# Spreading the attention messages in eight VectorE instructions instead of two

## What was changed

The spreading of a step was one instruction for each of the two fp16 parts, over all eight batches (2,080 elements per partition). It becomes one instruction for each pair of batches and part (520 elements per partition), batches outermost. The inputs, the output and the semaphore after the last instruction stay.

```diff
-                        for part in range(2):
-                            last = vec.tensor_tensor(M[:, h, :, part * HIV:(part + 1) * HIV].rearrange("p r (t f) -> p r t f", f=VAL),
-                                                     vh[:, :, part, :].unsqueeze(2).to_broadcast([P, BC, NHI, VAL]),
-                                                     Hm[:, :, :].rearrange("p r (t f) -> p r t f", f=VAL), ALU.mult)
+                        for r in range(0, BC, 2):
+                            for part in range(2):
+                                last = vec.tensor_tensor(M[:, h, r:r + 2, part * HIV:(part + 1) * HIV].rearrange("p r (t f) -> p r t f", f=VAL),
+                                                         vh[:, r:r + 2, part, :].unsqueeze(2).to_broadcast([P, 2, NHI, VAL]),
+                                                         Hm[:, r:r + 2, :].rearrange("p r (t f) -> p r t f", f=VAL), ALU.mult)
                         last.then_inc(spread_ready, 1)
```

## The computation

```python
h = (x_flat @ W_gat).reshape(M, HEADS, NUM_EXPERTS)          # 4 heads, 4 values each
a_src = (h * att_src).sum(-1)
a_dst = (h * att_dst).sum(-1)
e = leaky_relu(a_src[src] + a_dst[dst], negative_slope=0.2)  # src, dst: edges and self loops
ee = exp(e - segment_max(e, dst)[dst])
denom = segment_sum(ee, dst)
agg = segment_sum(h[src] * (ee / denom[dst])[:, :, None], dst)
```

## The kernel as it stood

| what | us |
|---|---|
| time, median of 3 runs | 2793.38 (2790.39 to 2793.63) |
| the profiled execution, its own time | 2787.8 |
| its span in the profile | 2785.8 |
| GpSimd busy in indirect loads (line 685, 848 of them) | 846.1 |
| GpSimd idle ahead of them | 282.7 |
| VectorE busy in the spreading (line 1558, 212 instructions) | 253.8 |
| TensorE busy in `add_up` (line 1027) | 792.0 |
| TensorE idle ahead of it | 165.0 |

### Its profile

How to read it: one execution, slowest core, us unless ns; L and a number is a source line. 1 busy time by engine, 2 the same in 40 slices (tenths; PEclk the granted TensorE clock), 3 DMA queues, 4 the chain that set the end, 5 groups by cost and what they waited for, 6 DMA issues and landing times. The chain is left out here.

```text
span 2785.8 us, 77477 instructions
## 1 busy us (share of the span) xinstructions
PE 2447.3 (88%) x26176; PEld 2076.6 (75%) x26176; DVE 2175.0 (78%) x6940; ACT 1660.6 (60%) x2310; POOL 1067.4 (38%) x1388
## 2 busy tenths in 40 slices
PE   3769999999999993888888888888888759999999
PEld 2559999999999992777777777777777636666666
DVE  6868888888888875888888888888888775556556
ACT  2534444444444444777777777777777645555554
POOL 0012222222222213777777777777777400000000
PEclk9889999999999995999999999999999979999999
DMA  5300000000000004211211211111111120000000
GB/s 148 133 10 24 24 24 24 24 24 24 24 24 25 24 27 127 36 33 35 35 32 36 36 32 36 35 33 36 32 36 32 21 68 15 15 8 15 14 9 17
DMA packets 112470, 97.61 MB, mean 35 GB/s; under 512 B 41851, under 2 KB 96027, under 8 KB 112315
## 3 DMA queue, kind: packets, MB, share of 16 engines
q1 hardware_dynamic: 83675, 85.14, 10.3%
q0 software_dynamic: 28768, 12.15, 4.4%
HBM read 79.84 MB, written 23.76 MB: 37 GB/s over the span
## 5 line engine op out<-in xcount | busy, mean ns | idle before, releaser
L685 POOL DMA_INDIRECT rows<-att_table,istage x848 | 846.1, 998 | 282.7 <-issue 282.4
L1027 PE MATMUL PS<-M,S 128*128 128x260 f16 x6784 | 792.0, 277 | 165.0 <-DVE M L1558 165.0
L1027 PEld LDWEIGHTS PS<-M,S 128*128 128x128 f16 x6784 | 658.0, 98 | 279.9 <-issue 173.0
L746 ACT CAST C<-PS 128x392 f16<-128x392 f32 x800 | 402.7, 503 | 463.4 <-PE PS L951 463.4
L959 PE MATMUL PS<-XR,C 128*128 128x257 f16 x2499 | 603.6, 278 | 0.0
L960 PE MATMUL PS<-XR,C 128*128 128x256 f16 x2499 | 590.1, 272 | 0.0
L798 ACT ACTIVATE ST<-lob,minus_node 128x1024 f16<-128x1024 f16 x432 | 460.0, 1135 | 4.2 <-DMA lob<-lo_rows 4.2
L951 PE MATMUL PS<-OHC,Sl 128*128 128x98 f16 x3200 | 421.0, 266 | 2.2 <-DVE OHC L1340 2.2
L803 ACT ACTIVATE ST<-ST 128x4096 f16<-128x4096 f16 x108 | 390.7, 3617 | 0.1
L1338 DVE TENSOR_TENSOR Sl<-iota_four,low 128x512 f16<-128x512 f16 x800 | 337.1, 421 | 30.9 <-DVE xnb L1387 11.5
L951 PEld LDWEIGHTS PS<-OHC,Sl 128*128 128x128 f16 x3200 | 312.6, 115 | 13.4 <-issue 2.5
(11 more groups left out here) (309 smaller groups left out, 2410.0 us busy)
## 6 DMA issues: line engine op xcount, KB each, us to landing
lob<-lo_rows SPq DMA_DIRECT2D x108, 256.0 KB
rows<-att_table,istage POOLq DMA_INDIRECT x848
xin<-x_pad SPq DMA_DIRECT2D x50, 128.0 KB, 2.0
x_next<-xnew SPq DMA_DIRECT2D x50, 128.0 KB, 1.7
XR<-x_next SPq DMA_DIRECT2D x7, 896.0 KB, 11.2
x_pad<-in_x_dram SPq DMA_DIRECT2D x1, 6250.0 KB
out_dram<-XR SPq DMA_DIRECT2D x12, 512.0 KB
W_see<-in_L_ffn_W_dram SPq DMA_DIRECT2D x100, 56.0 KB, 1.8
```

Of the source, the lines that this page charges most:

```text
L685: pool.indirect_dma_start(rows[:, h, k, :], None, atable, bass.IndirectOffsetOnAxis(ap=istage[:, h * BC + k:h * BC + k + 1], axis=0)).then ...
L746: nc.scalar.copy(C[:, h, :, k * CPS * WN:(k + 1) * CPS * WN].rearrange("p a (w r) -> p w a r", r=WN), PS[:, k % 2, 0:CPS * KW].rearrange(" ...
L1027: last = nc.tensor.matmul(PS[:, j, 0:HIV], S[:, h, r, j * P:(j + 1) * P], M[:, h, r, part * HIV:(part + 1) * HIV], start=False, stop=False ...
```

## A guess before measuring

GpSimd's indirect loads were taken as the attention stage's bound; 106 steps at 0.03 us gave 3 us, or 17 us with boundaries 0.02 us closer. The forecast was 2788 us, 5 us faster, range 2770 to 2808 us.

## On the chip

About level: a run takes 0.21% less time than it did.

The changed kernel takes 2784.91 us (median of 19 runs, 2778.89 to 2787.72), the kernel before 2790.39 us over as many runs: a ratio of 0.9979 (95% interval 0.9971 to 0.9986), 5.5 us or 0.2% faster.

The account below looks back on a forecast made before the run.

Parts of the forecast that it names:

- GpSimd's indirect loads bound the stage, and VectorE's own time has slack: Attention stage: 848 loads busy 846.1 us, waiting for no other engine; VectorE waits 1.21 us a step for gathered rows.
- A load is held until the VectorE instruction then running ends: Load beginning 0.86 us into the spreading takes 1.20 us, the next 0.94 us; 0.26 us read as holding by VectorE's instruction.
- In the step the held load loses 0.13 us and the next one about 0.1 us, instead of 0.26 us for the first alone: Held load waits for the third boundary at 1.02 us; the next, starting at 2.24 us, falls inside: 0.23 us together.
- 106 steps alike at 0.03 us, so 3 us: Holds of GpSimd's loads fall from 0.26 to 0.23 us a step, over all 106 steps: 3 us.
- a lean towards closer boundaries: Spreading with boundaries 0.02 us closer: holds sum to 0.10 us a step, and the gain is 17 us.
- 28 us is the most that the change can give back: GpSimd's load inside the spreading: its 0.26 us hold, removed in all 106 steps, gives at most 28 us.
- Slower by 28 us if each boundary cost 0.38 us: Spreading at 0.38 us start to start: both loads wait about 0.26 us, 2821 us; slower by over 0.2%: chance 0.25.

## Looking back

### Why the prediction was right in its time and wrong in where it comes from

The main cause of the measured 5.5 us (2790.39 to 2784.91 us): in seven of the 106 steps a load of GpSimd that begins 0.31 us into VectorE's spreading took 1.75 us, because it was held until the first 2,080-element instruction ended; with 520-element instructions it meets a boundary and takes the 0.94 us of an undisturbed load. These seven steps became 4.48 us shorter in all, of the 5.6 us by which the whole row of loads became shorter. In the other steps the gain is nearly given back within the same step: one load's hold (its time beyond 0.94 us) falls from 0.26 to 0.12 us, and the next load, which used to begin at the spreading's end, is now held for 0.11 us.

- *GpSimd's indirect loads bound the stage, and VectorE's own time has slack.* Right. With nearly all of the spreading left out the kernel is only about 30 us faster, though 2.1 us of VectorE's work goes from each of 106 steps. The holds read from the trace of before come to 31 us (0.26 us in 99 steps and 0.81 us in seven); the row of loads became 26.9 us shorter, so that the total comes so near to 31 us is partly chance. With the change VectorE's spreading grew to 2.81 us, as forecast (2.8 us), and was taken from its wait for the gathered rows (1.21 to 0.68 us in one usual step).
- *A load is held until the VectorE instruction then running ends.* Right, and shown by moving the boundaries: four equal instructions of four batches are 0.33% slower than two long ones (the load takes 1.27 us instead of 1.20 us), four instructions of six and two batches are 0.78% faster (0.94 us). The work on VectorE is the same in both, so neither its time nor the number of instructions explains the difference of 34 us. With two, four, six or eight instructions alike, the typical held load is released 0.04 to 0.05 us ahead of the recorded start of VectorE's next instruction, for holds from 0.04 to 0.80 us.
- The Trainium skill, "SBUF — State Buffer", section "Summary: rules for kernel authors", says that where a VectorE instruction has two SBUF inputs and the GpSimd instruction reads SBUF, the one that comes second is blocked until the other has finished. The trace agrees for the indirect loads, which read their offsets from SBUF (`istage` in their rows): the holds of 0.26, 0.53 and 0.81 us all end about where a VectorE instruction does. The section "Who interferes with whom" of the same page in the Trainium skill tells of a probe in which this kind of VectorE instruction did not stall DMA; for these loads the measurement decides, and they are stalled. Whether it is the instruction's reading or its writing that holds a load, no run here tells apart.
- *In the step the held load loses 0.13 us and the next one about 0.1 us, instead of 0.26 us for the first alone.* Right in the mechanism, and close in size: typically 0.12 and 0.11 us. On average over 89 of the other 99 steps it is 0.14 and 0.11 us, so the two loads together give back about 0.01 us and not the forecast 0.03 us, a small difference of two nearly equal terms.
- *106 steps alike at 0.03 us, so 3 us.* This step failed. The other steps gave 1.3 us (0.015 us in each of the 89 not next to a long idle time or an end of the loop, too little to be told from their scatter), and seven steps stood in another place: GpSimd's idle time of about 2 us ahead of their second load puts the third at 0.31 us into the spreading. Their 4.48 us were not in the sum, although the load of 1.75 us stood in the trace of before. The forecast of 5 us faster was the 3 us with a lean towards closer boundaries; that it met the measured 5.5 us was luck, as the gain came from a term that the sum left out.
- *28 us is the most that the change can give back.* Nearly right: the whole price of the spreading is about 30 us, the seven steps included.
- *Slower by 28 us if each boundary cost 0.38 us.* It did not happen; eight instructions in 2.81 us, the last of 0.42 us, are 0.34 us from start to start, as estimated.

The split between the seven steps and the others rests on one profiled execution of each kernel.

### What to carry to other kernels

Where GpSimd's indirect loads are the bound, look at the length of every load by its place in the step, not at the mean (998 and 991 ns here): a long one mostly began inside a VectorE instruction here, and its length says by how much it was held. Cutting that instruction helps only as far as it brings the next boundary closer behind the load's beginning. A cut at another place can cost: with four equal instructions the time was 1.0033 of before. A well placed one is worth more than many: with four instructions and an estimated boundary at 0.88 us, just behind the load's beginning at 0.86 us, it was 0.9922, with eight equal ones 0.9979. Look also for steps out of the ordinary: seven of 106 carried most of this change.

### What was not expected

- GpSimd's idle time of about 2 us in every fourteenth step, that is every seventh pass of its loop, in the traces of before and after alike; what makes it stays open, as does why the load right behind it takes 1.20 to 1.21 us in all six kernels.
- In most steps (77 of the 99 usual ones before, 62 after) the load two ahead of the held one, which begins beside two one-hot instructions of VectorE, takes 1.05 to 1.14 us instead of 0.94 us. Its hold too typically ends 0.05 us ahead of the start of VectorE's next instruction, so here an instruction with a single tensor input (`S<-iota_lo,estage`, with one scalar for each partition) holds a load as well. It is so in all six kernels, and stays as a cost of 0.10 to 0.14 us a step on average.
- The step lengths here are taken from start to start. The Trainium skill, "Perfetto Trace Analysis", section "GPSIMD Engine Instruction", advises this spacing over the reported spans; here the idle time between loads is a steady 0.30 us in the usual steps, so that both readings agree.
